# Attention and channel mix: key stacks of the head on two queues, a later load of rows, an earlier projection, and key spans of three blocks shared with VectorE

**Trace summary.** How to read it: one execution, slowest core, us unless ns; L and a number is a source line. 1 busy time by engine, 2 the same in 40 slices (tenths; PEclk the granted TensorE clock), 3 DMA queues, 4 the chain that set the end, 5 groups by cost and what they waited for, 6 DMA issues and landing times.

```text
span 393.3 us, 8154 instructions
## 1 busy us (share of the span) xinstructions
PE 366.5 (93%) x2334; PEld 230.3 (59%) x2334; DVE 328.4 (83%) x860; ACT 339.0 (86%) x697; POOL 290.9 (74%) x485
## 2 busy tenths in 40 slices
PE   8666899999999999999999999999999998998984
PEld 5243346666566666666566666665666665665562
DVE  6257778999899989999899989999899988997654
ACT  4246999999999999999999999999999998986743
POOL 4704677887698778987698768887699777778633
PEclk9958699999999999999999999999999999999988
DMA  7745577622955247632954257531773262000001
GB/s 267 156 118 117 119 206 169 116 41 56 187 136 80 75 77 183 109 65 52 182 141 96 54 98 182 92 88 34 125 152 82 55 111 39 16 15 18 27 15 40
DMA packets 51244, 39.24 MB, mean 100 GB/s; under 512 B 33088, under 2 KB 42880, under 8 KB 51072
## 3 DMA queue, kind: packets, MB, share of 16 engines
q1 hardware_dynamic: 50480, 37.01, 43.7%
q10 hardware_dynamic: 720, 1.71, 1.6%
HBM read 26.38 MB, written 12.06 MB: 98 GB/s over the span
## 4 chain that ended last, share of the span: by engine, by line
PE 64%; ACT 20%; DMA 6%; issue 4%; DVE 3%; SPq 2%; POOL 1%; ACTq 0%; POOLq 0%; DVEq 0%
PE av_ps L1324 14%; PE score_ps L1304 10%; PE gen L1343 8%; PE gen L1414 7%; PE proj_ps L1221 6%; PE max_ps L1286 6%; ACT probs L696 6%; PE gen L1401 3%; PE gen L1384 3%; ACT windows L711 2%; ACT x L731 2%; DMA qs<-q_parts 2%; ACT out_t L769 2%; PE av_ps L1359 2%; ACT act_k L761 2%
## 5 line engine op out<-in xcount | busy, mean ns | idle before, releaser
L510 POOL TENSOR_SCALAR_AFFINE_SELECT probs<-probs 128x512 f32<-128x512 f32 x252 | 165.0, 671 | 52.0 <-ACT probs L696 50.9
L696 ACT ACTIVATE probs<-score_ps 128x512 f32<-128x512 f32 x252 | 142.6, 593 | 14.1 <-PE score_ps L1304 13.2
L965 DVE TENSOR_REDUCE neg_max<-max_ps 128x3 f32<-128x480 f32 x146 | 88.9, 631 | 12.2 <-PE max_ps L1286 11.9
L1304 PE MATMUL score_ps<-qs,ks 98*128 98x512 bf16 x252 | 87.9, 389 | 4.3 <-ACT probs L696 3.1
L711 ACT COPY windows<-ks 96x640 bf16<-96x640 bf16 x124 | 86.9, 727 | 4.8 <-DMA ks<-k_parts 4.8
L1324 PE MATMUL av_ps<-probs,vals 128*32 128x512 f32 x488 | 59.9, 606 | 0.0
L1006 DVE SCALAR_TENSOR_TENSOR mix<-diff,first,x_t 128x128 f32<-128x128 f32 x128 | 52.5, 453 | 2.9 <-POOL diff L538 2.6
L1286 PE MATMUL max_ps<-windows,q_tiles 128*128 128x160 bf16 x420 | 51.8, 239 | 1.0 <-DVE neg_max L965 0.9
L1286 PEld LDWEIGHTS max_ps<-windows,q_tiles 128*128 128x128 bf16 x420 | 36.4, 100 | 20.8 <-issue 3.7
L1304 PEld LDWEIGHTS score_ps<-qs,ks 98*128 98x128 bf16 x252 | 21.4, 98 | 39.9 <-issue 29.5
L517 POOL TENSOR_TENSOR rstd<-var,minus_half 128x1 f32<-128x1 f32 x64 | 35.4, 553 | 10.8 <-DVE var L989 10.7
(11 more groups left out here) (112 smaller groups left out, 612.0 us busy)
## 6 DMA issues: line engine op xcount, KB each, us to landing
q_parts<-parts SPq DMA_DIRECT2D x42, 128.0 KB, 2.2
out<-out_t SPq DMA_DIRECT2D x32, 128.0 KB, 2.4
qs<-q_parts SPq DMA_DIRECT2D x7, 576.0 KB, 6.9
x_t<-x_feat SPq DMA_DIRECT2D x7, 512.0 KB, 9.3
x_in<-x_nat SPq DMA_DIRECT2D x7, 512.0 KB, 3.8
ks<-k_parts SPq DMA_DIRECT2D x42, 80.0 KB, 3.2
qs<-q_parts SPq DMA_DIRECT2D x8, 384.0 KB, 8.0
qs<-q_parts SPq DMA_DIRECT2D x14, 192.0 KB, 5.9
```

The lines of the kernel that those rows point to most:

```text
L510: nc.gpsimd.affine_select(out=v, in_=v, compare_op=ALU.is_ge if i % 2 else ALU.is_gt, fill=0.0, base=0, pattern=[[0, HPG], [sign, BLK]], c ...
L696: nc.scalar.activation(probs[:, buf, i], score_ps[i % 2][:, :], ACT.Exp, scale=SCALE).then_inc(s_exp, 1)
L965: nc.vector.tensor_reduce(neg_max[:, TPB * i:TPB * i + n], max_bank(t, j, i)[:, 0:n * TILE_KEYS].rearrange("p (n k) -> p n k", k=TILE_KEYS ...
L1304: nc.tensor.matmul(score_ps[i % 2][:, :].rearrange("p (h q) -> p h q", q=BLK), ks[0:ROWS + MPARTS, par, g, k0:k0 + BLK], qs[0:ROWS + MPART ...
```

**Old kernel.**

- time, median of 3 runs: 394.36 us (394.3 to 394.94)
- profiled execution: 395.03 us, span 393.3 us
- PE busy: 366.5 us (93%)
- ACT busy: 339.0 us (86%)
- DVE busy: 328.4 us (83%)
- POOL busy: 290.9 us (74%)
- granted TensorE clock, mean: 0.966

**Task.**

```python
q = (x @ Wq + bq).reshape(b, s, N_GROUPS, GROUP_SIZE, D_H)      # 4 groups x 4 heads x 16
k = (x @ Wk + bk).reshape(b, s, N_GROUPS, D_H)
v = (x @ Wv + bv).reshape(b, s, N_GROUPS, D_H)
scores = einsum('bghqd,bgkd->bghqk', q, k) / sqrt(D_H)
scores = where(i - 128 >= j or i < j, -1e9, scores)             # window of 128 keys
out = (softmax(scores) @ v) @ Wo + bo
x = layernorm(x + out)
xr, xk = (mu * x + (1 - mu) * x_prev for mu in (mu_r, mu_k))    # x_prev: the token before
x = layernorm(x + sigmoid(xr @ W_r) * (square(relu(xk @ W_k)) @ W_v))
```

**Change tried.** The six DMAs that stack the keys of the head are issued three by SP and three by ACT. On ACT the load of the first rows (`first_rows`) moves behind the window copies of blocks 0 and 1, and the first eviction of superblock 1 (`high_part(1, 0)`) moves ahead of the copies of block 0. On TensorE the third projection of superblock 1 and its turn of the values (`v_turn(1)`) move ahead of the first maxima, with six further matmuls on an idle tile between them. On POOL the first two sums of rows and bias (`x_plus_bo`) move into step 0, behind its masks. Besides, VectorE copies two of the four groups of the key spans of blocks 2, 3 and 4, which ACT copied before, and the semaphore counts follow.

```diff
--- before.py
+++ after.py
@@ -76,6 +76,7 @@
     k_dram = nc.dram_tensor("k_parts", [PARTS, DKV, S], BF16, kind="Internal").ap()
 
     HEAD = 2
+    SHARED = 5
     SPILLS = 16 * PARTS * QCH
     FEWER = SPILLS - 16 * QCH * (SB_BLKS - HEAD)
     K_STACKS = 16 * NREP
@@ -398,7 +399,7 @@
 
                 sp.wait_ge(h_spill_k, 16)
                 sp.nop(nofuse=True)
-                for r in range(NREP):
+                for r in range(NREP // 2):
                     sp.dma_start(ks[r * DH:(r + 1) * DH, 0, :, WINDOW:WINDOW + HEAD * BLK],
                                  k_dram[K_PART[r], :, head].rearrange("(g d) t -> d g t", d=DH)).then_inc(h_stack_k, 16)
 
@@ -576,9 +577,7 @@
                 low_part(0, 1)
                 low_part(0, 2)
                 ones(1)
-                x_plus_bo(0)
                 low_part(1, 0)
-                x_plus_bo(1)
 
             def step(s, j, par, project, coming, maxima, scores):
                 t = s * SB_BLKS + j
@@ -616,6 +615,8 @@
                 if ahead and j == 0:
                     low_part(s + 1, 2)
                 if s == 0 and j == 0:
+                    x_plus_bo(0)
+                    x_plus_bo(1)
                     low_part(1, 1)
                     low_part(1, 2)
 
@@ -769,6 +770,13 @@
                 nc.scalar.activation(out_t[:, u % 2], y2[u % 2][:, :], ACT.Identity, bias=shift2[u % 2][:, 0:1],
                                      scale=rstd2[u % 2][:, 0:1]).then_inc(s_out, 1)
 
+            def head_stack_k():
+
+                act.wait_ge(h_spill_k, 16)
+                for r in range(NREP // 2, NREP):
+                    act.dma_start(ks[r * DH:(r + 1) * DH, 0, :, WINDOW:WINDOW + HEAD * BLK],
+                                  k_dram[K_PART[r], :, head].rearrange("(g d) t -> d g t", d=DH)).then_inc(h_stack_k, 16)
+
             def head_stack_q():
 
                 act.wait_ge(h_spill_q, 16 * QCH * HEAD)
@@ -797,17 +805,18 @@
                 high_part(0, 0, proj_ps)
                 high_part(0, 1, max_ps[0])
                 middle_part(0, 0)
+                head_stack_k()
                 head_stack_q()
                 high_part(0, 2, max_ps[1])
                 middle_part(0, 1)
                 middle_part(0, 2)
-                first_rows()
+                high_part(1, 0, gen0)
                 window_copy(0, 0, 0, 0, 0)
                 window_copy(0, 0, 0, 0, 1)
-                high_part(1, 0, gen0)
                 high_part(1, 1, gen1)
                 window_copy(1, 0, 1, 0, 0)
                 window_copy(1, 0, 1, 0, 1)
+                first_rows()
                 middle_part(1, 0)
 
             def step(s, j, par, project, coming, maxima, scores):
@@ -834,6 +843,7 @@
                     exps(t, 3, j % 2)
                 if more:
                     window_copy(t + 2, s2, j2, p2, 1)
+                if more and t + 2 >= SHARED:
                     window_copy(t + 2, s2, j2, p2, 2)
                 if f1:
                     att_t_copy(t - 1)
@@ -847,7 +857,7 @@
                     exps(t, 5, j % 2)
                 if coming and j == 3:
                     middle_part(s + 2, 0)
-                if more:
+                if more and t + 2 >= SHARED:
                     window_copy(t + 2, s2, j2, p2, 3)
                 if f5:
                     second_norm(t - 5)
@@ -1082,9 +1092,13 @@
 
             def window_half(t):
 
-                dve.wait_ge(h_stack_k, K_STACKS)
+                s, j = t // SB_BLKS, t % SB_BLKS
+                if t < HEAD:
+                    dve.wait_ge(h_stack_k, K_STACKS)
+                else:
+                    dve.wait_ge(s_stack_k, s * K_STACKS + K_STACKS)
                 g = GROUPS // 2
-                nc.vector.tensor_copy(windows[0:ROWS, t, g:], sliding(0, t, g, GROUPS - g)).then_inc(s_window_v, 1)
+                nc.vector.tensor_copy(windows[0:ROWS, j % 2, g:], sliding(s % 2, j, g, GROUPS - g)).then_inc(s_window_v, 1)
 
             def start():
                 constants()
@@ -1140,6 +1154,8 @@
                 if maxima:
                     turn_max(t + 1, j + 1)
                 if maxima and (project or j < SB_BLKS - 2):
+                    if t + 2 < SHARED:
+                        window_half(t + 2)
                     tile_q(t + 2, s if j < SB_BLKS - 2 else s + 1, *at(j, par, 2))
                 if f1:
                     normalise(t - 1)
@@ -1248,11 +1264,9 @@
                 if i == 0:
 
                     pe.wait_ge(s_tiles, t + 1)
-                    if not later(t, 2):
-                        pe.wait_ge(s_window, (t + 1) * WINDOW_OPS // 2)
+                    pe.wait_ge(s_window, (t + 1) * WINDOW_OPS - min(t + 1, SHARED) * WINDOW_OPS // 2)
+                    if t < SHARED:
                         pe.wait_ge(s_window_v, t + 1)
-                    else:
-                        pe.wait_ge(s_window, (t + 1) * WINDOW_OPS - WINDOW_OPS)
                     if later(t, 1):
 
                         pe.wait_ge(s_max, t * NMAXB - 1)
@@ -1426,6 +1440,9 @@
                 v_turn(0)
                 project_chunk(1, 0, 1, gen0)
                 project_chunk(1, 1, 1, gen1)
+                project_chunk(1, 2, 1, av_ps)
+                keep_running(score_ps[0], 6)
+                v_turn(1)
                 keep_running(score_ps[0], 6)
                 max_scores(0, 0, 0, 0)
                 max_scores(0, 0, 0, 1)
@@ -1433,8 +1450,6 @@
                 max_scores(0, 0, 0, 3)
                 max_scores(0, 0, 0, 4)
                 max_scores(0, 0, 0, 5)
-                project_chunk(1, 2, 1, av_ps)
-                v_turn(1)
 
             def step(s, j, par, project, coming, maxima, scores):
                 t = s * SB_BLKS + j
```

**Effect.** Change in run time: -0.42%.

The changed kernel takes 393.63 us (median of 20 runs, 391.63 to 396.6). The kernel before, timed 20 times beside it, takes 395.81 us (394.3 to 397.72); its three runs known at the time of the prediction gave 394.36 us. The ratio is 0.9958 (95% interval 0.9940 to 0.9977), so the change saves 0.42% or about 1.66 us of 395 us (the two medians lie 2.18 us apart), where the prediction had 2.16 us of 394.36. The profiled execution of the changed kernel took 393.02 us, its span is 391.3 us, 2.0 us shorter than before.

The account below looks back on a forecast made before the run. In the first 55 us the chain was taken not to be TensorE's, which is full by 65 us. Terms of 0.4, 1.2 and 0.5 us sum to 2.1 us, giving 392.2 us, range 390.0 to 394.7.

Parts of the forecast that it names:

- the copies: Steps 0 and 1: half of ACT's copies go to VectorE, which has over 2 us free; counted as 1.2 us won.
- the key stack: Head: issued on two queues without the rows beside it, the keys land 1 to 2.5 us sooner.
- the eviction: Head: superblock 1's first eviction, now before the window copies, costs about 1.2 us; net with the key stack likeliest 0.4 won.
- the clock: Step 0: a TensorE kept busier by the moved projection and turn gets a better clock, worth some 0.5 us.
- the forecast sum: Whole change: the terms for key stack net of eviction, copies and clock together save 2.1 us.
- full on TensorE as forecast: By 65 us TensorE is full, and what was won ahead of it should stay won, as a shift.
- The strongest way to the other side: Head: eviction and turn delay the first maxima, added matmuls run at half clock; about 395.7 us; slower had 0.13.

**Why the prediction had the direction right and the sizes wrong.**

The main cause of the 0.42% is the head of the kernel, not the shared copies. The rows with the maxima of block 0 leave for the queries' stack 2.1 us sooner, counted from when the key spill of the head was issued. Of these, 1.2 us come from TensorE's clock: the first maxima run at full clock, and from their start until their rows leave it takes 4.93 us instead of 6.09. This repeats in every trace, 4.93 us in the five with full clock there, 6.03 to 6.10 us in the four with half, and 5.71 us in the one in which the clock fell on the way. The other 1.0 us is an earlier start of the maxima, and of that the size is uncertain, since two traces of the kernel before differ by 1.1 us. With VectorE's copies taken back and only the change of the head left, the kernel took 0.9963 of before, against 0.9958 for the whole change, and its trace keeps step with that of the changed kernel to 0.03 us at 63 us. The timing alone does not part the two causes: with only the keys, the rows and the sums changed the kernel took 0.9983 of before (0.9958 to 1.0008), with only TensorE kept busy 0.9981 (0.9946 to 1.0016).

**The step that failed: the copies.** The prediction counted 1.2 us for the key spans that VectorE takes over, because ACT was busy 8.96 of 10 us in 35 to 45 us and 1.23 us and 0.63 us of copies stood in the chain that ended last. Part of that was misread: of the two copies in the 1.23 us only one moves to VectorE, and the 0.63 us are the first copy of step 1, which stays on ACT and stands in the chain of the changed kernel still. The chain thus held some 0.6 us of copies that the change takes away. They gave about 0.1 us. Against the kernel with the copies taken back, the fourth exponentials of step 0 came 0.37 us sooner and the next 0.08 us, since other work stands ahead of them: ACT waits for VectorE, and VectorE for the queries of blocks 2 and 3, which land at 35.3 us. At block 4 nothing is left: its rows leave 53.59 us after the key spill with the shared copies and 53.49 us without. With the queries of blocks 2 and 3 loaded sooner, 0.3 us more came out of step 0. And in step 0 ACT already stands idle 0.70 us for a score that TensorE computes at half clock. A share of the chain tells what stood there, not what would come in its place.

**Sized wrong: the key stack and the eviction.** The prediction had the keys landing 1 to 2.5 us sooner, the eviction of superblock 1 costing 1.2 us ahead of the window copies, and 0.4 us net. The keys landed 4.5 us sooner (by 16.81 against 21.29 us). With only the key stack split, the first rows of the input loaded later and their sums with the bias moved, the maxima of block 0 left for the queries' stack 1.7 us sooner, counted from when the key spill was issued, and not 4.5, because the queries land at 20.5 us and the maxima need them too. With the eviction in front as well, but TensorE's order of before, they left only 0.7 us sooner: the eviction costs 1.0 us, about as forecast (that run also has the shared copies, which stand behind this point). Net 0.7 us, from one trace of each kernel, against the forecast 0.4.

On issuing from two engines, the Trainium skill, "DMA: Bandwidth & Descriptors", section "Issuing engines are not separate DMA queues", states that it saves only the sequencer's time for issuing. The sequencer's part here is 1.2 us (the last key DMA is issued by 13.96 us instead of 15.15), and the keys gained 4.5 us; since the load of the rows and the order of the transfers changed with it, no run here tests that rule by itself. The rest, an argument and not measured by itself, is order: before, ACT issued the queries' stack from 13.72 us, while half of the keys were still to be issued; after, all keys are issued ahead of it, and the rows wait until 21.67 us.

**Right in kind, in another place and larger: the clock.** The prediction gave 0.5 us to a better clock in step 0. Step 0 got no better clock: 0.50 from about 30 us, where it had fallen at about 36 us before, and from its first score to the exponentials in the middle of it, at 39.08 us, it took 7.95 us instead of 7.66. The gain came ahead of it, in the first maxima: TensorE, busy with the projection, the turn and idle matmuls, held the full clock through them, and they took 3.3 us instead of 4.4. With TensorE's order put back the clock was 0.50 again, the maxima took 4.3 us, and 1.4 us of gain at block 0 was gone, 1.2 us of it still at block 4. In the kernel before, 26 more idle matmuls and nothing else kept the clock at 1.00 and gave 0.9 us at block 0, 0.6 us at block 4. The timed runs agree on the clock: their mean granted clock has a median of 0.979 in the changed kernel and 0.980 in the kernel before with the 26 idle matmuls, against 0.971 in 59 runs of the kernel before and 0.971 in the changed kernel with TensorE's order put back; the other variants that keep TensorE's new order have 0.976 to 0.980, without the second six idle matmuls 0.972. The Trainium skill, "TensorE: Matmul & The Clock Gate", Part 1, says that the clock is set by how busy TensorE has lately been; the traces agree: 0.50 at 20 us in the kernel before, with TensorE idle since 16.6 us, and 1.00 where it was kept busy.

**The sum.** Keys, rows and sums bring 1.7 us at block 0, the eviction takes 1.0 us back, TensorE's order brings 1.4 us: 2.1 us, each from one trace of a kernel. That this meets the forecast sum of 2.1 us, and that the gain of 1.66 us came near the 2.16 us forecast, is luck in the parts: the copies missed 1.1 us, and the clock and the key stack gave 1.2 us more than forecast. At block 4 1.6 us is left, counted from the key spill, or 1.42 us in plain time; from there the steps are full on TensorE as forecast, and at block 31 1.05 us is left in plain time, so that what was won did not stay whole. The profiled spans differ by 2.0 us, because another 0.95 us arises in the last 36 us: the clock falls to 0.50 near 377 us in the kernel before and not in the changed one. No term of the prediction stands for that.

**The level.** The forecast 392.2 us was 2.16 us off the 394.36 us known then. Timed 20 times, the kernel before is at 395.81 us, so the time came out at 393.63 us, 1.43 us above the forecast, with a gain of 1.66 us by the ratio (2.18 us by the medians). Measured against the later level of before, 392.2 us would have been a gain of 0.9%, more than twice what came.

**The strongest way to the other side** was that the eviction and the turn hold up the first maxima and the idle matmuls run at half clock. They do hold them up: the maxima could have started at 21.7 us and start at 22.20. But these matmuls ran at full clock and kept it, and the loss came back in the maxima.

**What stays open.** Why the clock falls near 377 us in the three traced kernels that keep the key stack on one queue and the rows early (36.0 us from the maxima of block 31 to the end), and not in the seven others (34.9 to 35.0 us), was not found: TensorE's instructions there are the same. Nor is it shown that the fall belongs to a kernel. The split, three of three against none of seven, speaks for it, but each kernel has one trace (the kernel before two), and the mean granted clock of a run moves within the kernel before alone from 0.966 to 0.976 over 59 runs, more than 4 us at 0.64 would make (0.004, an estimate from these traces). It is worth 1 us, half of the difference of the profiled spans, and how much of the timed 0.42% it makes is open too. So is which of the split of the keys, the later rows and the moved sums brings the keys forward.

**What to carry to other kernels.**

Ahead of the first stage that waits for its inputs, look at the granted clock as well as at the waits: work that TensorE must do anyway, moved into the idle time in front of that stage, can pay twice: here it also took the first maxima from 4.4 to 3.3 us. Before pricing a copy that is taken off a busy engine, see whether the copies in the chain are the ones that move, and find what that engine's next operation waits for once the copy is gone; here a DMA and the scores stood 0.4 us behind it. And where a faster transfer feeds a stage that needs two, its gain ends at the second.

**What was not expected of the hardware.**

A launch varies at its start: the head's key spill was issued between 8.99 and 10.05 us in the ten traces, and two profiles of the kernel before differ by another 1.1 us by the maxima of block 0 (19.76 and 20.84 us from that issue). Single runs of one kernel spread over 391.63 to 396.6 us. Counting from an early event of the same trace takes out the first of these and not the second, so effects of 0.5 us are placed only where a stretch repeats from trace to trace, as that of the first maxima does.

The clock of the last stage differs between traces of kernels whose instructions there are the same: 0.64 and 0.67 in 376 to 380 us in two profiles of the kernel before, 0.57 with TensorE kept busy at the start, 1.00 in the changed kernel.
